# Which engine makes the low halves of five to seven down-weight slots, and when

## The diff under test

The low half of slot 4 moves ahead of the third batch's scatters on GpSimd. The low halves of slots 5 and 6 move from GpSimd to VectorE, where each stands one step after its split on ScalarE, just behind the low part of a head's attention. The waits of ScalarE and TensorE on these slots follow from `DN_FIRST`: slots from 5 on are counted by `w_last` instead of `w_lo`. The expert phase splits slots 7 to 17 as before, now counted from `DN_IN_D`, which is 7.

```diff
-        DN_EARLY, DN_IN_D, DN_FIRST = 7, 7, 7
+        DN_EARLY, DN_IN_D, DN_FIRST = 7, 7, 5
...
                         if b == B - 2:
-                            for s in range(4):
+                            for s in range(DN_FIRST):
                                 dn_lo(s)
                         scatter_rows(b)
-                if k == JOB["E", TB * (B - 2) + TB - 1]:
-                    for s in range(4, DN_IN_D):
-                        dn_lo(s)
             scatter_rows(B - 1)
...
                 if 4 <= i < G + 4:
                     d_attn_lo(i - 4)
+                if i - 1 in SPLIT_AT and SPLIT_AT[i - 1][0] == "dn" and SPLIT_AT[i - 1][1] >= DN_FIRST:
+                    dn_lo(SPLIT_AT[i - 1][1])
...
-                if 2 * HEAD + 1 <= n < 2 * HEAD + 1 + EX - DN_FIRST:
-                    dn_lo(DN_FIRST + n - 2 * HEAD - 1)
+                if 2 * HEAD + 1 <= n < 2 * HEAD + 1 + EX - DN_IN_D:
+                    dn_lo(DN_IN_D + n - 2 * HEAD - 1)
```

More of the change, by code:

```diff
@@ L1326, in e_chosen, with dn_lo @@
                 step(V.tensor_reduce(ws[:, TB * b:TB * b + TB, :], eq[:, :, :, :], AX.X, ALU.add))
+            def dn_lo(s):
+                hi, lo = split_out("dn", s)
+                dve.wait_ge(w_hi, SPLIT["dn", s] + 1)
+                V.tensor_tensor(lo, split_in("dn", s), hi, ALU.subtract).then_inc(w_last, 1)
             G = B * NH
@@ L1404, in shared_out @@
                                        ALU.add).then_inc(e_ys, 1)
[L1406 to L1410, removed]
             def combine(part, t):
@@ L1782, in _ @@
                     expert_x_hi(UNITS[n + 2][1])
-                if 2 * HEAD + 1 <= n < 2 * HEAD + 1 + EX - DN_FIRST:
-                    split_hi("dn", DN_FIRST + n - 2 * HEAD - 1)
+                if 2 * HEAD + 1 <= n < 2 * HEAD + 1 + EX - DN_IN_D:
+                    split_hi("dn", DN_IN_D + n - 2 * HEAD - 1)
                 if n < UNITS_N:
```

## The program it belongs to

```python
x = x + tanh(g_xattn[1]) * _L1_xattn_ref(_layernorm(x), ctx, mask, ...)
x = x + tanh(g_ffn[1]) * _L1_ffn_ref(_layernorm(x), ..., w1, w2, sh_gu_w, sh_down_w)

# inside _L1_ffn_ref
...
hid = hidden_states + attn_out                      # 16 heads, 4 batches of 256 rows
x2 = rmsnorm(hid, ln2_w).reshape(-1, h)
probs = softmax(x2 @ gate_w.T)
top_w, top_i = top_k(probs, 4)
top_w = top_w / sum(top_w)
act = silu(g) * u                                   # g, u = x2 @ w1[e], 16 experts, I = 176
routed = einsum("te,teh->th", wfull, act @ w2[e].T)
shared = silu(sg) * su @ sh_down_w.T
return hid + routed + shared
```

## Baseline

| | |
|---|---|
| time, median of 3 runs | 777.39 us (775.07 to 779.87) |
| profiled execution, its own time | 777.61 us |
| profiled execution, span of the core | 775.2 us |
| TensorE busy, matmuls | 633.3 us (82%) |
| VectorE busy | 623.9 us (80%) |
| ScalarE busy | 449.1 us (58%) |
| GpSimd busy | 174.8 us (23%) |
| mean granted TensorE clock | 0.928 of full speed |

### Profiler output for the unedited kernel

The page is one execution under the profiler, slowest core; times in us unless marked ns, Lnnn a source line. Parts: engine busy times, 40 slices in busy tenths (PEclk is TensorE's granted clock), DMA queues, the critical chain, the costliest instruction groups (busy, mean ns, idle before and its releaser), DMA issues. The chain is left out here.

```text
span 775.2 us, 15801 instructions
## 1 busy us (share of the span) xinstructions
PE 633.3 (82%) x4745; PEld 489.6 (63%) x4745; DVE 623.9 (80%) x2267; ACT 449.1 (58%) x1107; POOL 174.8 (23%) x216
## 2 busy tenths in 40 slices
PE   3778356898788793779999999999998689999990
PEld 2555223676667681557878778877896467577760
DVE  6769569999997886867888889888878378988877
ACT  1842124887778772546666565665577227765642
POOL 4423311111000010100011041104024431544435
PEclk9979756999999995989999999999999889999995
DMA  9601289900200025000011121112110223344455
GB/s 325 237 29 35 67 265 350 334 9 9 109 15 8 2 109 216 28 1 2 15 28 43 41 86 42 43 28 85 54 42 30 92 88 105 114 128 129 133 171 170
DMA packets 50157, 74.02 MB, mean 95 GB/s; under 512 B 5212, under 2 KB 42044, under 8 KB 48924
## 3 DMA queue, kind: packets, MB, share of 16 engines
q1 hardware_dynamic: 43644, 59.09, 24.0%
q0 software_dynamic: 4560, 12.72, 4.6%
q10 hardware_dynamic: 1872, 1.21, 0.5%
HBM read 39.44 MB, written 33.56 MB: 94 GB/s over the span
## 5 line engine op out<-in xcount | busy, mean ns | idle before, releaser
L657 POOL TENSOR_TENSOR rstd<-powin,nhalf 128x1 f32<-128x1 f32 x51 | 38.1, 751 | 338.3 <-DVE powin L724 270.9
L2091 PE MATMUL bank<-arm 128*128 128x256 f16 x768 | 95.5, 275 | 2.3 <-DVE arm L1142 2.3
L1473 ACT COPY arm<-bank 128x512 f32<-128x512 f32 (+5 forms) x135 | 70.8, 565 | 44.2 <-PE bank L1855 31.1
L2091 PEld LDWEIGHTS bank<-arm 128*128 128x128 f16 x768 | 75.6, 99 | 18.8 <-issue 3.3
L1723 ACT ACTIVATE armW<-bank 128x512 f16<-128x512 f32 x64 | 38.0, 594 | 67.3 <-PE bank L2091 67.2
L2315 PE MATMUL bank<-arm 128*128 (+1 forms) x378 | 68.1, 317 | 0.8
L1549 ACT ACTIVATE arm<-arm,nmC 128x256 f32<-128x256 f32 x128 | 57.2, 505 | 10.9 <-DVE nmC L989 10.1
L1995 PE MATMUL bank<-arm 128*68 128x128 f32 x512 | 61.8, 275 | 0.6 <-ACT arm L1473 0.6
L1995 PEld LDWEIGHTS bank<-arm 128*68 128x68 f32 x512 | 58.0, 142 | 2.5 <-issue 1.2
L690 POOL DMA_INDIRECT ytab<-arm x47 | 45.2, 961 | 63.7 <-ACT arm L1775 63.7
L2249 PE MATMUL bank<-arm 128*128 128x256 f16 x384 | 53.8, 278 | 3.1 <-issue 3.0
(11 more groups left out here) (295 smaller groups left out, 1579.7 us busy)
## 6 DMA issues: line engine op xcount, KB each, us to landing
xtab<-hid SPq DMA_DIRECT2D x3, 5848.0 KB, 36.3
arm<-in_w_moe SPq DMA_DIRECT2D x25, 256.0 KB, 2.7
arm<-xtab SPq DMA_DIRECT2D x47, 136.0 KB, 2.1
arm<-ytab SPq DMA_DIRECT2D x3, 1024.0 KB, 6.8
arm<-in_kwT SPq DMA_DIRECT2D x1, 2048.0 KB, 8.7
arm<-in_qwT SPq DMA_DIRECT2D x1, 2048.0 KB, 8.1
arm<-in_vwT SPq DMA_DIRECT2D x1, 2048.0 KB, 8.1
arm<-in_owT SPq DMA_DIRECT2D x1, 1536.0 KB, 6.6
```

The costliest lines, as they stand in the source:

```text
L1473: A.copy(dst, src).then_inc(s, 1)
L2091: last = M(bank[g % 2][:, S * k:S * k + S], split_piece(kind, q)[:, w_, 512 * i + HD * at:512 * i + HD * at + HD], xT2[:, x_, i, S * b:S * ...
```

## Expected

The prediction took the draining attention pipeline to be bound by a chain through all engines, not any engine's load. Sum: 777.4 - 3.25 (wait) + 0.2 (VectorE) - 0.8 (clock) = 773.5 us, range 769.8 to 776.8 us.

## Measured

The kernel needs nearly the same time, 0.36% less.

The changed kernel took 774.51 us (median of 20 runs), the kernel before 777.53 us (median of 20 runs). The ratio is 0.9964, with a 95% interval of 0.9946 to 0.9982: 2.8 us less, between 1.4 and 4.2 us. Three of the 20 runs of the changed kernel (867.94, 959.19 and 1629.45 us) were disturbed and are not in the ratio; without them its median is 773.66 us and its mean 774.00 us, against a mean of 776.83 us before. The ratio is close to that of the means; the medians without the disturbed runs lie 3.9 us apart. In a second comparison, on the same chip as the experiments, it took 773.73 us (12 runs) against 776.13 us (35 runs), a ratio of 0.9975 (0.9957 to 0.9993). The profiled core has a span of 773.5 us, before 775.2 us.

What follows compares the result with a forecast made beforehand.

Steps and rivals of the forecast that it cites:

- The wait goes, minus 3.25 us: Draining attention: ScalarE no longer waits before scaling slot 6 for slot 4's low half behind GpSimd's eight scatters; minus 3.25 us.
- The low half of slot 4 slides the scatters, at no cost, since GpSimd is idle behind them: GpSimd, third batch: scatters start at most 1.14 us later, with 5.91 us of idle time behind them; small cost.
- 0.2 us for two more operations on VectorE: VectorE, attention drain: two added operations of 0.68 us, on an engine busy 0.42 of 5 us; counted as plus 0.2 us.
- A clock given back, minus 0.8 us: TensorE, 605 to 610 us: granted clock 0.83; a shorter idle gap may give back the cost, estimated at 0.8 us.
- The expert phase behind should simply start earlier: Expert phase after the attention: TensorE is busy there, so the phase just starts earlier; no term of its own.

## Looking back

### Why the prediction was right, and which terms were mis-sized

The main cause of the measured gain is the removed wait. Before, ScalarE stood idle for 3.25 us before it scaled slot 6, because slot 4's low half lay behind eight scatters in GpSimd's program order. With that low half alone moved ahead of the scatters the kernel took 774.22 us; with it alone put back, and VectorE's part of the change kept, it took 777.69 us; the whole change took 773.73 us on the same chip, and the kernel before 776.13 us.

How the wait turns into time differs between executions. On that chip 12 of the 35 runs of the kernel before took 773.09 to 774.12 us, and the fastest third of the changed kernel's runs 773.00 to 773.47 us: there the change gains under 0.7 us. The other 23 spread up to 779.42 us, while none of the 12 runs of the changed kernel was above 775.94 us. With the low half put back, ten of 12 took 777.32 us or more. So on that chip the gain is mostly that the long executions are missing. How much of that is the wait's own time, and how much is the granted clock, was not separated.

The prediction was 773.5 us, a gain of 3.9 us, from 769.8 to 776.8 us. The measured gain is 2.8 us (1.4 to 4.2); on the chip of the experiments it was 1.9 us by the ratio (0.5 to 3.3) and 2.4 us by the medians. The direction held, and so did the mechanism of the wait. The size lay within the range although two terms were too favourable, by 0.6 and 0.8 us. Point by point:

- **"The wait goes, minus 3.25 us": the mechanism was right, the term too large.** In the profiles ScalarE's next task behind slot 6, the copy of a head's attention, came 5.79 us behind the cast of slot 5 before (601.54 to 607.33) and 3.14 us behind it after (602.60 to 605.74), which is 2.65 us less. The rest turned into a new wait: ScalarE is now early, and stands idle for 0.62 us until TensorE has finished the projection of an earlier head. A removed wait is worth its length only down to the next one behind it.
- **"The low half of slot 4 slides the scatters, at no cost, since GpSimd is idle behind them": right on the scatters, but a cost was missed.** The scatters began 1.19 us later, and GpSimd still had 4.99 us idle behind them. But the low half now runs at 594.84 us, next to VectorE's normalising operation on the chain. That operation took 1.06 us instead of 0.29 us, 0.77 us more. With the low half taken off GpSimd it took 0.29 us again. This is the missed term. It needed one look at what VectorE does at the new place of the operation.
- **"0.2 us for two more operations on VectorE": too much.** They took 0.68 us each, and VectorE was waiting for ScalarE for another 1.61 us behind each. They cost the chain nothing.
- **"A clock given back, minus 0.8 us": in the drain more than that, in the sum not shown.** From ScalarE's copy to the end of the attention there were 5.73 us before (607.33 to 613.06) and 4.40 us after (605.74 to 610.14), 1.33 us less, with a granted clock of 1.00 instead of 0.83. With only slot 4's low half moved, no wait and 6.8 us at 1.2 GHz in the drain, it was 6.22 us. In the changed kernel's profile the expert units then took as much more: from the end of the attention to the first scatter of the last batch it took 17.14 us before and 18.52 us after, 1.38 us more, with 10.2 us at 1.2 GHz in that stretch instead of 6.9 us. In another execution of the same changed kernel it was 6.8 us and 17.22 us. So the low clock goes with the execution as well as with the change, and its mean effect on the time stays open.
- **"The expert phase behind should simply start earlier": right, apart from that clock.** From the last batch's first scatter to the end it was 145.0 us before and 144.8 us after. It need not be so: with slot 4's low half on VectorE too, it was 146.7 us in one profile, and TensorE waited 0.96 us of that for a load of the scattered rows.

The sum with measured terms, the clock aside, is -2.65 + 0.77 = -1.9 us. Two pairs of traces, each with and without the wait and alike in their time at 1.2 GHz, differ by 1.4 and 1.8 us up to the last batch's first scatter. The two ratios give 2.8 and 1.9 us, so the sum lies within both intervals. The forecast of -3.9 us was 1.1 us too large by the first and 2.0 us by the second.

The Trainium skill, "SBUF — State Buffer", section "Who interferes with whom", says that GpSimd and a VectorE operation in a two-port mode share one pair of ports, that whichever starts first holds it for its whole instruction, and that `tensor_scalar` can be such an operation. The trace agrees: GpSimd's subtraction ran from 594.84 to 595.99 us, and VectorE's `tensor_scalar`, begun at 595.01, ended at 596.07 us. By that rule a hold-up of this kind could have been looked for.

### What to carry to other kernels

When a wait is removed, follow the engine to its next task and look for the wait that ends last there: that one caps the gain, here at 2.65 of 3.25 us. When an operation is moved to an idle place on GpSimd, read what VectorE does in those microseconds, as a short operation there can be held until GpSimd's ends. And compare traces only at like granted clock, since 3.4 us more at 1.2 GHz went with 1.2 to 1.7 us here, and this whole change is worth 1.9 to 2.8 us.

### What the runs showed of the hardware

- **GpSimd's subtraction held up a small VectorE operation as long as a large one.** One more operation was hit, before the change (1.08 us) as after it: a `tensor_scalar` on 128x2 numbers took 1.09 us in the changed kernel, beside a low half on GpSimd (585.99 to 587.14 us). Not every operation is held: VectorE's `scalar_tensor_tensor` at 577.99 us took its usual 0.42 us beside the low half that ran from 577.76 to 578.91 us.

```profile
586.08 1.09 DVE L1310 TENSOR_SCALAR lg<-lg,tg 128x2 f32<-128x2 f32 x1
```

- **The time at 1.2 GHz in one stretch differs between executions of one kernel.** It was 10.2 and 6.8 us in two profiles of the changed kernel. Over all the kernels tried, the stretch from the end of the attention to the last batch's first scatter took 14.32 us with none of it, 15.98 us with 3.4 us, 17.22 us with 6.8 us and 18.52 us with 10.2 us, or 1.2 to 1.7 us more from each to the next. The Trainium skill, "TensorE: Matmul & The Clock Gate", section "What's actually happening", says that how many matmuls run at the lower rate varies from run to run of the same kernel, and says it of a kernel's start. These traces show such a difference in the middle of one.
- **The low clock in the drain does not need ScalarE's wait.** With only slot 4's low half moved ahead of the scatters, the clock was low in the drain in both profiles (means of 0.62 and 0.51 in the 5 us from 605 us) without ScalarE's wait. In the three profiles with slots 5 and 6 on VectorE as well and no wait, it was 1.00 up to 615 us. Up to the fall TensorE's work came at the same times. The matmul that starts at 604.10 us in the first profile of the whole change is 13.64 us behind ScalarE's cast of slot 3 there, and it is 13.64 us behind it in the second one and in both profiles with only slot 4's low half moved. Five profiles are too few to tell a rule from chance. Why it fell in the one kernel and not in the other wasn't tried.
- **Much of the spread of the kernel before goes with the mean clock of the run.** Of its 35 runs on the experiments' chip, the eight at a mean of 0.936 took 773.09 to 774.12 us, and the nine at 0.928 776.13 to 778.45 us. Two runs of the changed kernel at 0.936 on the same chip took 773.00 and 773.47 us. One run of the kernel before at 0.937 took 778.15 us, so the mean clock doesn't tell all. At 0.936 the change is worth less than in the median, and what takes up the rest there stays open.
